# Depthwise tap bands: weights laid out by output row, split once, one product per band on GpSimd

## The diff under test

The host now sends the taps already laid out by partition and output row: for each partition, each channel group and each of the 3 horizontal offsets, 6 values, one for each output row, zero where the row isn't under the tap. They come in one DMA of 128 x 1296 f32. GpSimd splits them into a high and a low half-precision part, and writes each of the twelve slices of `bands` (2 ranges of groups, 3 offsets, high and low) as one product of the taps and an 8 x 8 identity pattern, both read with broadcast. The twelve products have no waits between them. The clearing of the borders in `ystage`, with its wait for the stored table, comes after them and no longer before.

```diff
--- before.py
+++ after.py
@@ -57,7 +57,7 @@
 QUADS = CG // QUAD
 
 
-def conv_kernel(nc, x, w_qk, w_dw, masks_in, select_in, w_proj_t, temperature, wide_w, wide_t, bias,
+def conv_kernel(nc, x, w_qk, taps_rows, place_in, select_in, w_proj_t, temperature, wide_w, wide_t, bias,
                 group_sel, ident_in, res_eye_in, out):
     f32, f16 = mybir.dt.float32, mybir.dt.float16
     ALU = mybir.AluOpType
@@ -155,10 +155,10 @@
         wide_tmp = view(16384, HQK, [2, PIECES])
         eye_tmp = view(17408, P, [C])
         wv_tmp = view(26112, P, [2, C])
-        wcol = view(27648, P, [TG + GV, TAPS])
-        masks = view(30240, P, [3, BAND])
-        band_sum = rows_sp[:, :].bitcast(f32).rearrange("p (g n) -> p g n", n=BAND)
-        band_tmp = view(3072, P, [TG, BAND])
+        place = view(25600, P, [TC])
+        place16 = view(25632, P, [TC], f16)
+        taps = view(27648, P, [TG + GV, 3, TOUT])
+        taps16 = view(32832, P, [2, TG + GV, 3, TOUT], f16)
 
         first_rows = xa_lo[:, :, :].rearrange("p h w -> p (h w)").bitcast(f32)\
             .rearrange("p (s k n) -> p s k n", s=FIRST_SLOTS, k=2)
@@ -361,12 +361,11 @@
                 (wv_tmp[:, 0, :], w_qk[0:CA, QK:3 * C]),
                 (wv_tmp[0:CB, 1, :], w_qk[CA:C, QK:3 * C]),
                 (wv_tmp[CB:P, 1, :], w_qk[CA:C, QK:3 * C]),
-                (masks, masks_in),
+                (place, place_in),
                 (wide_tmp[:, 0, :], wide_w[0:HQK, :]), (wide_tmp[:, 1, :], wide_w[HQK:C, :]),
             ):
                 sp.dma_start(dst, src).then_inc(const_loaded, 16)
-            for r in range(2 * TR):
-                sp.dma_start(wcol[r * TC:(r + 1) * TC].rearrange("p g t -> p (g t)"), w_dw).then_inc(taps_in, 16)
+            sp.dma_start(taps, taps_rows).then_inc(taps_in, 16)
 
             sp.wait_ge(pads_zero, 1)
             zero_px = xa_hi[:, 0:ZERO_IN, :].rearrange("p r w -> p (r w)")
@@ -631,30 +630,24 @@
                     nc.gpsimd.memset(lines[:, :, at:end], 0.0).then_inc(borders, 1)
 
             pool.wait_ge(const_loaded, 16 * N_CONST)
-            pool.wait_ge(taps_in, 16 * 2 * TR)
+            pool.wait_ge(taps_in, 16)
+            nc.gpsimd.tensor_copy(place16, place).then_inc(band_step, 1)
+            nc.gpsimd.tensor_copy(taps16[:, 0], taps).then_inc(band_step, 1)
+            pool.wait_ge(band_step, 2)
+            nc.gpsimd.tensor_tensor(taps16[:, 1], taps, taps16[:, 0], ALU.subtract).then_inc(band_step, 1)
+            pool.wait_ge(band_step, 3)
+            for g0, g1 in ((0, TG), (TG, TG + GV)):
+                for dx in range(3):
+                    for low in range(2):
+                        shape = [P, g1 - g0, TOUT, TC]
+                        value = taps16[:, low, g0:g1, dx, :].rearrange("p g (r a) -> p g r a", a=1).to_broadcast(shape)
+                        here = place16.rearrange("p (a b c) -> p a b c", a=1, b=1).to_broadcast(shape)
+                        band = bands[:, low, g0:g1, dx, :].rearrange("p g (r c) -> p g r c", c=TC)
+                        nc.gpsimd.tensor_tensor(band, value, here, ALU.mult).then_inc(band_step, 1)
+            pool.wait_ge(band_step, 3 + 2 * 3 * 2)
             pool.wait_ge(consts_made, 1)
             pool.wait_ge(table_stored, 32)
             clear_borders(ystage, ((0, 1), (1 + W, WP)))
-
-            n = 0
-
-            def after(ins):
-                nonlocal n
-                n += 1
-                ins.then_inc(band_step, 1)
-                pool.wait_ge(band_step, n)
-
-            for g0, g1 in ((0, TG), (TG, TG + GV)):
-                for dx in range(3):
-                    total, part = band_sum[:, 0:g1 - g0], band_tmp[:, 0:g1 - g0]
-                    for dy in range(3):
-                        mask = masks[:, dy:dy + 1, :].to_broadcast([P, g1 - g0, BAND])
-                        tap = wcol[:, g0:g1, dy * 3 + dx:dy * 3 + dx + 1].to_broadcast([P, g1 - g0, BAND])
-                        after(nc.gpsimd.tensor_tensor(part if dy else total, mask, tap, ALU.mult))
-                        if dy:
-                            after(nc.gpsimd.tensor_tensor(total, total, part, ALU.add))
-                    after(nc.gpsimd.tensor_copy(bands[:, 0, g0:g1, dx, :], total))
-                    after(nc.gpsimd.tensor_tensor(bands[:, 1, g0:g1, dx, :], total, bands[:, 0, g0:g1, dx, :], ALU.subtract))
             pool.sem_inc(bands_made, 1)
 
             def add_pair(n, slot):
@@ -1670,8 +1663,12 @@
     both = np.stack([ch[:CA], np.concatenate([ch[CA:], ch[CA:]])], axis=1)
     group_sel = (both[:, :, None] // GC == np.arange(GROUPS)[None, None, :]).astype(np.float32)
 
-    p, n, d = np.arange(P)[:, None, None], np.arange(BAND)[None, None, :], np.arange(3)[None, :, None]
-    masks = ((p % TC == n % TC) & (p // (2 * TC) - n // TC == d)).astype(np.float32)
+    w_taps = np.concatenate([w_dw[order].reshape(TC, TG, 3, 3), w_dw[2 * C:].reshape(TC, GV, 3, 3)], axis=1)
+    taps_rows = np.zeros((TR, 2, TC, TG + GV, 3, TOUT), np.float32)
+    for r in range(TOUT):
+        for dy in range(3):
+            taps_rows[r + dy, :, :, :, :, r] = w_taps[None, :, :, dy, :]
+    place = np.tile(np.eye(TC, dtype=np.float32), (2 * TR, 1))
 
     select = np.zeros((HC, HEADS, 2, P), np.float32)
     for d in range(C):
@@ -1685,8 +1682,8 @@
     arrays = {
         "x": a["x"],
         "w_qk": np.concatenate([w_qkv[order], w_qkv[2 * C:]]).T,
-        "w_dw": np.concatenate([w_dw[order].reshape(TC, TG * TAPS), w_dw[2 * C:].reshape(TC, GV * TAPS)], axis=1),
-        "masks": masks, "select": select,
+        "taps_rows": taps_rows.reshape(P, TG + GV, 3, TOUT),
+        "place": place, "select": select,
         "w_proj_t": a["L0_conv_w_proj"].T, "temperature": a["L0_conv_temperature"].reshape(HEADS),
         "wide_w": wide, "wide_t": wide.T, "bias": a["L1_conv_bias"],
         "group_sel": group_sel,
```

## The program it belongs to

```python
def reference(x, w_qkv, w_dw, temperature, w_proj, weights, bias):   # x: 8 x 192 x 128 x 128, f32
    qkv = einsum('bchw,oc->bohw', gn(x), w_qkv)                      # group norm, 32 groups
    qkv = depthwise_conv3x3(qkv, w_dw, padding='SAME')               # 9 taps for each of 576 channels
    q, k, v = split(qkv, 3)                                          # 4 heads of 48 channels
    q, k = l2norm(q), l2norm(k)                                      # along the 16384 pixels
    attn = softmax(einsum('bhcn,bhdn->bhcd', q, k) * temperature)
    x = x + einsum('bchw,oc->bohw', einsum('bhcd,bhdn->bhcn', attn, v), w_proj)
    return x + wide_depthwise_row_conv(gn(x), weights) + bias        # second layer
```

## Where the time went without the edit

| | |
|---|---|
| measured, median of 3 | 5959.79 us |
| the profiled execution | 5974.93 us, span 5973.3 us |
| busy: PE, PEld, VectorE (DVE) | 5170.1, 4340.5, 3755.0 us |
| busy: ScalarE (ACT), GpSimd (POOL) | 2913.6, 1678.5 us |
| GpSimd's band operations (lines 653 to 657) | first starts at 33.20 us, last at 170.44 us and takes 2.42 us |
| VectorE's first statistics aggregate (line 1183) | starts at 89.96 us |
| the five row blocks' first scaling (line 1219) | 122.67, 132.85, 144.46, 156.51, 169.38 us |

### Profiler output for the unedited kernel

One profiled execution on the slowest core, in us unless ns is written; L12 is line 12 of the kernel. 1 busy time (PEld: TensorE's weight loads), 2 busy tenths in 40 slices (PEclk: granted clock), 3 DMA queues, 4 the chain that ended last, 5 costly groups with the idle time before them and its releaser, 6 DMA issues. The chain is left out here.

```text
span 5973.3 us, 264369 instructions
## 1 busy us (share of the span) xinstructions
PE 5170.1 (87%) x107186; PEld 4340.5 (73%) x107186; DVE 3755.0 (63%) x7968; ACT 2913.6 (49%) x6260; POOL 1678.5 (28%) x1682
## 2 busy tenths in 40 slices
PE   0799989888998899888989898989998899978887
PEld 0577767777777777776777677767777777867777
DVE  6665666566656766576656665666567665555655
ACT  0453445344544445344534453445444453467777
POOL 7102620064005600361017300740056003811111
PEclk9899999999999999999999999999999999988988
DMA  5898889887997899788978798889977996699998
GB/s 158 214 254 217 228 218 254 213 222 207 253 240 208 212 238 252 203 216 227 254 206 232 206 255 217 225 212 241 251 205 213 235 250 177 173 275 294 307 295 263
DMA packets 1677458, 1377.17 MB, mean 231 GB/s; under 512 B 1295776, under 2 KB 1474800, under 8 KB 1657200
## 3 DMA queue, kind: packets, MB, share of 16 engines
q1 hardware_dynamic: 1651184, 1266.80, 79.2%
q0 software_dynamic: 25600, 100.67, 5.9%
HBM read 819.34 MB, written 547.90 MB: 229 GB/s over the span
## 5 line engine op out<-in xcount | busy, mean ns | idle before, releaser
L895 PE MATMUL bank<-bands,space 128*128 128x48 f16 x76032 | 2120.0, 184 | 262.3 <-issue 170.3
L895 PEld LDWEIGHTS bank<-bands,space 128*128 128x128 f16 x76032 | 2058.9, 98 | 337.3 <-issue 203.5
L1233 DVE TENSOR_TENSOR space<-bank,space 128x512 f16<-128x512 f32 (+1 forms) x1280 | 810.3, 639 | 610.0 <-ACT space L719 606.4
L719 ACT ACTIVATE space<-bank 128x512 f16<-128x512 f32 (+1 forms) x1280 | 716.9, 560 | 824.8 <-PE bank L880 435.2
L735 ACT ACTIVATE rows_sp<-bank 128x384 f16<-128x384 f32 (+1 forms) x1056 | 497.6, 481 | 914.4 <-PE bank L895 910.2
L1248 DVE TENSOR_TENSOR rows_sp<-bank,rows_sp 128x384 f16<-128x384 f32 (+1 forms) x1056 | 556.4, 544 | 597.3 <-ACT rows_sp L735 590.1
L672 POOL MEMSET space<- 128x384 f32 x8 | 3.3, 418 | 2991.6 <-DVE m L1335 2991.6
L880 PE MATMUL bank<-xa_hi,w 128*128 (+1 forms) x2048 | 629.7, 389 | 100.3 <-DVE xb L1226 69.8
L1618 ACT ACTIVATE mixed_out<-bank,shift,t_sd 128x128 f32<-128x128 f32 x1536 | 556.6, 474 | 172.3 <-PE bank L1600 128.9
L880 PE MATMUL bank<-xb,w 128*128 (+1 forms) x2048 | 625.9, 388 | 3.5 <-issue 3.5
L955 PE MATMUL bank<-m,rows_sp 128*128 128x192 f16 x5120 | 590.1, 249 | 24.7 <-DVE space L1268 16.6
(11 more groups left out here) (154 smaller groups left out, 8438.8 us busy)
## 6 DMA issues: line engine op xcount, KB each, us to landing
y_scratch<-space SPq DMA_DIRECT2D x768, 288.0 KB, 7.6
space<-y_scratch SPq DMA_DIRECT2D x176, 864.0 KB, 6.6
space<-y_scratch SPq DMA_DIRECT2D x88, 1728.0 KB, 7.8
space<-yv_scratch SPq DMA_DIRECT2D x176, 864.0 KB, 4.6
stage<-in_x SPq DMA_DIRECT2D x480, 256.0 KB, 4.2
zin<-z_scratch SPq DMA_DIRECT2D x64, 1536.0 KB, 7.7
out<-mixed_out POOLq DMA_DIRECT2D x64, 1536.0 KB, 9.1
z_scratch<-space SPq DMA_DIRECT2D x168, 576.0 KB, 5.2
```

Source lines behind the costliest of these rows:

```text
L719: nc.scalar.activation(slab[:, :, 0, 1:1 + W], rows(bank[:, 0:nr * W]), ACT.Copy).then_inc(y_hi, 1)
L895: last = nc.tensor.matmul(bank[:, i * BAND:i * BAND + nr * TC], tile[:, g_in + i, dx:dx + W], bands[:, w_low, g_band + i, dx, 0:nr * TC], ...
L1233: nc.vector.tensor_tensor(slab[:, :, 1, 1:1 + W], rows(bank[:, 0:nr * W]), slab[:, :, 0, 1:1 + W], ALU.subtract).then_inc(y_split, 1)
```

## Timing with the edit

The edit hardly moved the run time (-0.38%).

The changed kernel takes 5940.49 us (median of 22 runs, 5918.68 to 5968.92), the kernel before, on the same chips, 5964.18 us (22 runs, 5948.03 to 5982.55). The ratio is 0.9962, with a 95% interval of 0.9950 to 0.9974: it is faster, by 23.7 us, and not by the 51 us of the forecast's sum. It lies above the range of 5895 to 5934 us. The profiled execution took 5939.98 us (span 5938.3 us).

A forecast was written before the change was run, and what follows sets the result against it. The tensor engine was taken to bound the kernel over its span (5170 of 5973 us busy), the change acting only in the first 186 us; 29 + 18 + 4 = 51 us gave 5911 us, 8 times in 10 between 5895 and 5934 us.

The forecast's parts named there:

- the forecast's sum: Gain ahead of the first matmul on a band: 29 + 18 + 4 = 51 us, with all later images keeping their work.
- The price and the length of the band work: On GpSimd at the start: 6 x 4.13 plus 6 x about 2.2 us, 4 us for the split, ending by about 58 us.
- "36 + 12" operations: GpSimd band operations that the change was said to take out, in exchange for twelve products and a split.
- The scale chain free of GpSimd gives 29 us: From 90 us to the first pointwise matmul at 132.9 us, ten undisturbed VectorE operations lose their waits, together about 29 us.
- The row blocks at 7 us each give 18 us: Four row blocks, normalised by VectorE, come 12 us apart; at some 7 us each they give back about 18 us.
- The image loads start 4 us earlier: Sync queue: fifteen fewer DMA issues at 0.34 us start loads about 5 us earlier, less 1 us for the larger transfer.
- Some may go to VectorE's preparation: Part of the 51 us gain may be lost to VectorE's preparation, which the products now overlap; no size given.
- The strongest way to no gain: Twelve unwaited products keep VectorE from the wide table; at double cost, ready near 90 us, loads 60 us late, about 5970 us.

## Afterwards

### Why the prediction was wrong

The main cause of the measured outcome is that the change moved GpSimd's band work, much shortened, from one serial chain of VectorE onto another. The work is off VectorE's scale chain (from the end of the statistics to the first pointwise matmul) and the row blocks behind it, which gives about 46 us; it now lies on VectorE's preparation (the operations that make the weights and the wide table at the start), and that takes back 15 us against the kernel before, or 21 us against what the change would give with its products put after the preparation. With GpSimd merely waiting for VectorE's table, nothing else changed, the kernel took 5906.67 us (0.9909 of the kernel before), against 5940.49 us (0.9962) for the change as it is. Of these 34 us, the traces place 17.1 us ahead of the first band matmul; what the rest is isn't settled. The products could be so early because the change also moved GpSimd's wait for the stored table behind them: in the kernel before they stood behind it and began at 33.20 us, when the preparation had been over since 17.5 us. No run put exactly this wait back; the one for the finished table did its work.

- **The price and the length of the band work: right.** Six products at 4.13 us, six at about 2.2 us and 4 us of split were forecast, ending near 58 us. The changed kernel's products took 4.09 and 2.12 us on the mean (36.84 us together), the split 1.26 + 2.63 us, and the products ended at 54.5 us. Only the count of what goes away, "36 + 12" operations, was wrong: the trace of the kernel before has 18 products, 12 additions, 6 casts and 6 subtractions, 42 in all. Nothing in the sum used it.
- **The scale chain free of GpSimd gives 29 us: right.** From the statistics' end (the start of the first aggregate) to the first pointwise matmul it was 42.95 us (89.96 to 132.91) and is 13.93 us (104.89 to 118.82): 29.0 us less. With the products put back on this chain it was 45.3 us again.
- **The row blocks at 7 us each give 18 us: right within 2 us, with some luck.** From the first pointwise to the first band matmul it was 53.03 us and is 36.48 us: 16.6 us less, and the four blocks took 28.2 us. The forecast had no term for TensorE's clock: with the products put after the preparation the same four blocks took 31.9 us at a lower granted clock, and the gain of this stretch was 12.8 us.
- **The image loads start 4 us earlier (5 us for the saved DMA issues, less 1 us): wrong, and this is the step that failed.** They started 19.0 us later, at 49.37 us. The fifteen saved DMA issues did bring the end of the zero stores from 28.6 us to 24.75 us, and with the products put after the preparation the loads started at 26.49 us, 3.9 us earlier, so that the size of this term was right; but as it is the sync queue stood 23.8 us waiting for the table. The forecast named the overlap with VectorE's preparation in one sentence ("Some may go to VectorE's preparation") and gave it no price, though the trace of before had one: one waiting VectorE operation for each GpSimd operation, 4.11 us for an operation on two columns. Nine VectorE operations of the preparation were still to come when the first product started at 17.7 us. Six met products of about 4 us, three products of 2 us: some 30 us, which ends the preparation near 48 us. It ended at 48.45 us. The statistics phase, from the first load, then took 55.5 us and not 59.6 us, for a reason that no run shows, so that 14.9 us of the delay were left at its end.
- **The sum.** It stood at 29 + 18 + 4 = 51 us. In the trace it is 29.0 + 16.6 - 14.9 us: the first band matmul came 30.6 us earlier. (The three stretches make up the whole way to that matmul, so that their sum must fit and proves nothing more.) With the products put after the preparation that matmul came 47.7 us earlier, near the forecast. The measured gain of 5964.18 - 5940.49 = 23.7 us, with an interval of 15 to 30 us, lies somewhat lower; a second series of the same change gave 0.9956 (5933.29 us). Whether a few us of what is gained ahead of that matmul are given back later, or the runs merely scatter, isn't settled.
- **The strongest way to no gain: the right mechanism, too dear a size.** It had the table late because VectorE was kept out, but near 90 us, with half-precision products at double cost, and none of this delay was in the forecast's sum. The products cost no more than the single-precision ones, so the table came at 48.45 us. That the missing waits between the products were to blame was false as well: with a wait after each product VectorE's preparation ended at 49.0 us.

The rule behind the stretch is in the Trainium skill, "SBUF — State Buffer", section "Who interferes with whom": a copy or cast of VectorE in a two-port mode, and an operation with two SBUF inputs against a GpSimd operation that reads SBUF, contend with GpSimd for a shared port pair, which is a lock that is held for the whole instruction. The durations in the traces agree: casts and two-input operations of 0.22 to 0.56 us took 2.0 to 4.27 us beside a product, while the statistics operations took 0.67 us with and without GpSimd beside them, and a reduction 0.22 us. In which mode the casts ran, no trace shows.

### What to carry to other kernels

In these traces a row of short VectorE operations (casts, copies and operations with two inputs) beside a run of long GpSimd operations advanced by about one operation per GpSimd operation. It is an estimate and no law: in the kernel before, one such operation took 0.19 us right behind another that had waited, and the next one waited again (the POOL line is the GpSimd operation beside it):

```profile
99.53 1.65 DVE L1197 TENSOR_TENSOR st_t<-st_m 128x32 f32<-128x32 f32 x1
...
101.20 5.09 POOL L655 TENSOR_TENSOR rows_sp<-rows_sp,space 128x2304 f32<-128x2304 f32 x1
101.21 0.19 DVE L1198 TENSOR_TENSOR st_v<-st_v,st_t 128x32 f32<-128x32 f32 x1
101.43 4.90 DVE L1199 TENSOR_SCALAR st_v<-st_v 128x32 f32<-128x32 f32 x1
```

Before moving GpSimd work, count such VectorE operations at its new place and multiply by the length of one GpSimd operation; price the place it goes to as carefully as the one it leaves. Here the free place was beside the statistics, whose operations weren't stretched: one wait that put the band work there, or all of it but the split, was worth 17 to 20 us at the first band matmul in the traces. A wait that seems to guard only the end of a chain can also be what keeps two chains apart; look at what it held back before moving it.

### What the runs showed of the hardware

- A wait between GpSimd's operations let no more VectorE operations through: with one after each of the twelve products VectorE still passed one operation per product (4.14, 4.01 us), and the products took 37.86 us in place of 36.84 us.
- The contention cost GpSimd next to nothing: the twelve products took 36.84 us with VectorE waiting at nine of them and 36.34 us beside the statistics alone. In the 28.3 us from 17.7 us to 46.0 us VectorE shows as busy for 27.8 us in nine operations that take 0.2 to 0.6 us each without GpSimd beside them: the profile counts the time that they were held up as busy.
- TensorE's granted clock took part of a gain back. With the same work in four row blocks it was 0.95, 0.67, 0.79 and 0.96 with the products put after the preparation and 1.00, 1.00, 0.97 and 0.81 in the changed kernel, and the blocks took 31.9 and 28.2 us, with TensorE busy for 20.2 and 16.5 us. In both, TensorE had stood idle for 9.1 us before the first block and for about 2.9 us before the second. What made the clock fall in one place or another isn't settled.
